# Graph-attention and slice-attention kernel: setting up the edge tiles' first and last nodes, and the ends of the blocks

## The chip, the cores and the metric

The kernel runs on one core of a Trainium2 chip. The metric is the device time of one execution in microseconds, from the profiler; lower is better. A core has five engines that run their own instruction streams and meet at semaphores: TensorE (PE: matmuls and turns), VectorE (DVE), ScalarE (ACT), GpSimd (POOL: here mostly indirect transfers) and SyncE (SP: transfers and waits). Transfers are issued from the queues of SP, ACT and POOL.

## The reference, cut to what matters

```python
def _gat_layer(h, W, attn_l, attn_r, bias, src, dst):
    feat = (h @ W.T).reshape(-1, H, HID)
    el = einsum('nhd,hd->nh', feat, attn_l)
    er = einsum('nhd,hd->nh', feat, attn_r)
    e = leaky_relu(el[src] + er[dst], 0.2)
    m = segment_max(e, dst, N)
    ex = exp(e - m[dst])
    a = ex / maximum(segment_sum(ex, dst, N)[dst], 1e-9)
    return relu(segment_sum(a[:, :, None] * feat[src], dst, N) + bias)
...
x = x + gnn(layernorm(x), ..., node_type_24, src, dst)   # label encoder, then two _gat_layer
x = x + ffn(layernorm(x))                                # attention over 64 slices, 8 heads
```

There are 6250 nodes with 256 features and 106,250 edges, sorted by `dst`.

## The kernel before

The edges are padded to `ET` = 832 tiles of 128. `build` (L1888 on) runs six blocks one after another: `constants_and_weights` (the first block), `encode`, `edges(c, 1)`, `edges(c, 2)`, `slice_sums` and the last block, which writes the output. Each is a `with nc.Block()`. At its end every engine drains, signals and waits until GpSimd, which collects the five signals, releases all; the profile puts these instructions on the line of the `with`: L138, L385, L779 (both edge stages), L1357 and L1661. GpSimd's own drain comes before it collects. Inside a block only semaphores order the engines; each engine's order is the order in which its function is written.

**The first block** loads the weights and prepares what the later blocks read. `src` and `dst` come as 832 rows of 128 numbers: six groups of 128 rows and a seventh of 64 (`src_i`, `dst_i`, both from ACT's queue, `src` ahead). VectorE makes floats of them, subtracts from each row of `dst` its first number (`rel_f`), and TensorE turns them tile by tile, 128 rows at once: seven pairs of turns into two PSUM banks in alternation, each pair cleared by two copies of VectorE (`c.idx`, `c.rel`, L261 and L262). The first and the last node of each tile, 832 numbers each, come as two transfers of single elements from `dst_seq` (`c.base`, `lasts`, L175). VectorE casts them (L254, L255), and TensorE spreads them by a matmul with one row of ones, the firsts to 128 partitions (`c.base_bc`), the lasts to the four heads (`ends`), which ScalarE copies out of PSUM. In TensorE's queue behind that stand the label table (L320), the attention columns of both layers (`gext`, L329; the vectors `al` and `ar` come in 16 transfers of 64 numbers, L182), the fused products of the two weight matrices (L336) and a bias (L341). VectorE waits for the attention columns, then splits the label table into three bf16 parts (L274 to L282), then compares firsts and lasts of neighbouring tiles (`same`, `c.single`, `c.go_on`, `c.pass_on`, L286 to L290) and the neighbours in `seq` (L292). SP issues the weights and clears the table `er_start1` in memory, and waits until all of that has landed.

**`encode`** runs over 49 tiles of nodes. GpSimd scatters each tile's four numbers by `dst` (L434) and at the end waits for all scatters.

**`edges`** runs twice over the 832 tiles, in batches of 32. For each tile GpSimd gathers the 128 rows of `src` from the table of features (L833); VectorE and TensorE weight and sum them. In the first of the two, GpSimd at the end scatters 49 more tiles (L843) and waits for them. At the start a stage loads `er_start` (L791) and one row (`first_row`, L822).

## Time and profile before

| | us |
|---|---|
| three runs | 3104.02, 3110.59, 3110.99 (median 3110.59) |
| profiled execution | 3106.86 |
| its span, first to last instruction | 3105.1 |
| first block, to the first load of the next | 58.31 |
| PE / DVE / ACT / POOL busy over the span | 2207.3 / 2171.8 / 1033.2 / 1871.3 |

Times in the trace count from the start of the span. A queue's own instructions (waits, drains, the issue of a transfer) have the engine's name with a q (SPq) and don't count as busy. The end of a matmul is modelled; starts are measured. A transfer's landing is the time from its issue to its semaphore.

### The profile page before, as it was taken

Reading aid. Unit: us, or ns where it says so; the run is one execution under the profiler, and the core shown is the slowest. Engines: PE = TensorE matmul, PEld = TensorE weight load, DVE = VectorE, ACT = ScalarE, POOL = GpSimd, SP = SyncE. Lnnn points to the kernel's source line nnn. Section 1 sums busy time; section 2 is a strip of 40 time slices with the busy share of each in tenths; the row PEclk is TensorE's granted clock in tenths of the full one; section 3 lists DMA queues with packets and bytes.
Section 4 is the critical chain, followed back from the end, with each engine's and each line's share of the span. In section 5 each row is a group of like instructions: output and inputs, shape, how many; then the busy total and the mean of one; then the engine's idle time right before and its main releaser. Section 6 shows DMA issues by size and latency. Waiting matters only on the chain. (4 is left out here: it accounts for less than half of the span.)

```text
span 3105.1 us, 59314 instructions
## 1 busy us (share of the span) xinstructions
PE 2207.3 (71%) x10986; PEld 1807.4 (58%) x10986; DVE 2171.8 (70%) x8187; ACT 1033.2 (33%) x2720; POOL 1871.3 (60%) x1979
## 2 busy tenths in 40 slices
PE   4999993466666666666683466666666666679999
PEld 2666662355566666556572456565655565556668
DVE  4777774577777777777772677777777777787742
ACT  1555551233333333333330233333333333344420
POOL 0222224777777777777746777777777777614433
PEclk8999996677777777777785677777778877789989
DMA  5111113444444444444424444444444444311204
GB/s 132 41 44 46 45 45 101 112 112 112 112 112 112 112 112 112 112 110 112 111 66 142 112 112 112 112 112 112 112 112 112 112 112 112 94 52 60 69 28 141
DMA packets 169348, 303.37 MB, mean 98 GB/s; under 512 B 46195, under 2 KB 111989, under 8 KB 168614
## 3 DMA queue, kind: packets, MB, share of 16 engines
q0 software_dynamic: 84864, 228.80, 27.6%
q1 hardware_dynamic: 79414, 71.24, 7.6%
q10 hardware_dynamic: 4848, 1.29, 0.3%
q14 instruction: 194, 1.59, 0.2%
q8 instruction: 28, 0.46, 0.1%
HBM read 268.08 MB, written 33.08 MB: 97 GB/s over the span
## 5 line engine op out<-in xcount | busy, mean ns | idle before, releaser
L833 POOL DMA_INDIRECT rows<-table,idx_now x1664 | 1581.3, 950 | 506.9 <-issue 475.8
L1272 PE MATMUL p_part<-window,scaled 128*128 128x128 f32 x6656 | 1249.3, 353 | 214.7 <-DVE scaled L1030 133.1
L1272 PEld LDWEIGHTS p_part<-window,scaled 128*128 128x128 f32 x6656 | 1119.3, 256 | 305.5 <-ACT acc L1167 163.3
L1167 ACT ACTIVATE acc<-p_part 128x254 f32 x1664 | 638.4, 384 | 1221.7 <-PE p_part L1272 1134.5
L1030 DVE TENSOR_TENSOR scaled<-rows,p_w 128x512 f32<-128x512 f32 x832 | 564.9, 679 | 55.2 <-ACT fades L1153 53.0
L1040 DVE SCALAR_TENSOR_TENSOR acc<-acc,fades,p_part 128x1 f32 x3328 | 553.9, 207 | 32.0 <-ACT acc L1167 26.0
L1026 DVE TENSOR_TENSOR window<-p_w,rel 128x256 f32<-128x256 f32 x832 | 348.4, 419 | 121.6 <-PE p_part L1272 69.1
L434 POOL DMA_INDIRECT er_start<-fe,start_i x49 | 49.3, 1006 | 311.1 <-DVE fe L519 311.1
L1223 PE MATMUL p_e<-ident,el 128*128 128x128 f32 x52 | 20.7, 397 | 302.0 <-ACT el L1143 302.0
L917 DVE TENSOR_TENSOR e<-p_e,er_now 128x128 f32<-128x128 f32 x52 | 15.2, 291 | 258.5 <-PE p_e L1223 258.5
L1223 PEld LDWEIGHTS p_e<-ident,el 128*128 128x128 f32 x52 | 8.7, 167 | 312.0 <-issue 312.0
L608 PE MATMUL p_z<-w1a,xnT 128*128 128x512 f32 x392 | 187.6, 601 | 0.5 <-ACT xnT L554 0.5
L625 PE MATMUL p_fe<-fused,yT 128*128 128x264 f32 x784 | 184.0, 388 | 2.6 <-ACT yT L569 2.6
L569 ACT ACTIVATE yT<-p_zT,ln_b,ln_g 128x128 f32<-128x128 f32 x392 | 147.8, 466 | 52.4 <-PE p_zT L617 52.4
L625 PEld LDWEIGHTS p_fe<-fused,yT 128*128 128x128 f32 x784 | 146.1, 191 | 25.9 <-ACT yT L569 2.8
L1451 POOL TENSOR_TENSOR low<-logit,top 128x512 f32<-128x512 f32 x49 | 51.1, 1044 | 166.9 <-DVE top L1413 166.9
L1143 ACT ACTIVATE el<-rows 128x128 f32<-128x128 f32 x52 | 16.1, 309 | 330.0 <-DMA rows<-table,idx_now 330.0
L1252 PE MATMUL p_w<-ident,weight 128*128 128x128 f32 x52 | 19.5, 374 | 135.9 <-DVE weight L1013 135.9
L608 PEld LDWEIGHTS p_z<-w1a,xnT 128*128 128x128 f32 x392 | 71.5, 193 | 67.3 <-issue 65.0
L426 POOL DMA_INDIRECT rows<-in_dst,tile_i x49 | 47.1, 962 | 84.0 <-DVE tile_i L470 70.0
L1539 PE MATMUL p_sum<-xm,sw 128*128 128x258 f32 (+1 forms) x392 | 94.3, 384 | 3.7 <-POOL sw L1443 3.6
L485 DVE BATCH_NORM_STATS2 st<-p_z 128x6 f32<-128x512 f32 x49 | 34.2, 699 | 86.6 <-PE p_z L609 86.6
(291 smaller groups left out, 2540.6 us busy)
## 6 DMA issues: line engine op xcount, KB each, us to landing
rows<-table,idx_now POOLq DMA_INDIRECT x1664
table<-fe SPq DMA_DIRECT2D x49, 132.0 KB, 1.8
table<-fe_next SPq DMA_DIRECT2D x49, 132.0 KB, 1.8
x_rows<-xm SPq DMA_DIRECT2D x49, 128.0 KB, 1.7
x<-x_rows SPq DMA_DIRECT2D x49, 128.0 KB, 2.2
x<-in_x SPq DMA_DIRECT2D x48, 128.0 KB, 2.1
jx<-in_x SPq DMA_DIRECT2D x48, 128.0 KB, 2.2
out<-y SPq DMA_DIRECT2D x48, 128.0 KB, 1.7
```

What stands on the lines that cost most here:

```text
L434: nc.gpsimd.indirect_dma_start(out=d["er_start1"], out_offset=bass.IndirectOffsetOnAxis(ap=start_i[q][0:n, :], axis=0), in_=fe[q][0:n, D + ...
L569: a = A(yT[q][:, k * P:(k + 1) * P], p_zT[:, h, i * P:(i + 1) * P], ACT.Relu, bias=c.ln_b[:, k:k + 1], scale=c.ln_g[:, k:k + 1])
L608: M(p_z[q][:, h, :], xnT[q][:, k * P:(k + 1) * P], c.w1a[:, k, cols], start=k == 0, stop=False)
L625: m = M(p_fe[:, 0:ROW], yT[q][:, k * P:(k + 1) * P], c.fused[:, k, :], start=k == 0, stop=k == 7)
L833: nc.gpsimd.indirect_dma_start(out=rows[q][:, s, :], out_offset=None, in_=d[f"table{layer}"], in_offset=bass.IndirectOffsetOnAxis(ap=idx_n ...
L1026: V.tensor_tensor(window[:, slot(q, p)], iota[by].unsqueeze(1).broadcast_to([P, 2, P]), c.rel[:, bass.ds(2 * k, 2)].unsqueeze(2).broadcast ...
L1030: V.tensor_tensor(scaled[:, slot(q, p)].rearrange("p u (h f) -> p u h f", h=HEADS), rows[q][:, 2 * p:2 * p + 2, 0:D].rearrange("p u (h f) ...
L1040: o = V.scalar_tensor_tensor(out=col, in0=col, scalar=fades[q][:, a, s:s + 1], in1=p_part[s % RING][:, a * P:a * P + 1], op0=ALU.mult, op1 ...
L1167: A(c.acc[:, :, bass.ds(at[s % 8] + 1, P - 1)], p_part[s % RING][:, 0:2 * P].rearrange("p (a n) -> p a n", a=2)[:, :, 1:P], ACT.Copy).then ...
L1272: m = M(p_part[s % RING][:, a * P:(a + 1) * P], scaled[:, at, s % 2, a * P:(a + 1) * P], window[:, at, s % 2, :], start=True, stop=True)
L1451: nc.gpsimd.tensor_tensor(low[q][:], logit[q][:], wide(top[q][:]), ALU.subtract).then_inc(low_ready, 1)
L1539: m = M(p_sum[s][:, 0:D + 2], sw[q][0:n, s * P:(s + 1) * P], xm[0:n, j % XM, :], start=j == 0, stop=j == NT - 1)
```

## The change

The transfers of single elements for firsts and lasts are gone. VectorE multiplies the identity by a column of each tile group of `dst_f` (the first column for `firsts`, the last for `lasts`), which gives diagonal tiles, and TensorE spreads each by three matmuls with a square of ones. `dst` is loaded first, by SP, ahead of the weights; ACT loads `src` alone, the attention vectors follow in 8 transfers of two columns, then `seq`. The index turns come after the spreads: four tiles to a bank, `rel` first, into four banks; ScalarE copies out `rel`, VectorE `idx`. Two of those banks (0 and 1) are the label table's, so TensorE waits before it for `idx` and for ScalarE's second `rel` copy. `c.base` is cast from the first row of `c.base_bc`. Of the five comparisons VectorE does two ahead of the attention columns, and GpSimd the other three, each waiting for the one before. And all six blocks are opened with `no_gpsimd_drain=True`: GpSimd's drain at the end of a block is left out, its part in collecting and releasing stays.

```diff
--- before.py
+++ after.py
-        lasts = sb("lasts", [1, ET], I32)
-        base_f = sb("base_f", [1, ET])
...
+        firsts = sb("firsts", [P, 7, P])
+        lasts = sb("lasts", [P, 7, P])
+        ones = sb("ones", [P, P])
...
+        def edges_of(t, n, eng, done):
+            eng.dma_start(t[:, 0:WHOLE, :], d[n][0:WHOLE * P, :].rearrange("(g p) e -> p g e", p=P)).then_inc(done, 16)
+            eng.dma_start(t[0:LEFT, WHOLE, :], d[n][WHOLE * P:ET, :]).then_inc(done, 16)
+
+        with nc.Block(no_gpsimd_drain=True) as block:
...
+                edges_of(dst_i, "dst", sp, dst_in)
@@ -164,23 +171,18 @@
             def _(act):
-                rest_of = ET - WHOLE * P
...
+                edges_of(src_i, "src", act, src_in)
+                act.wait_ge(pool_done, 2)
...
-                    for t, at in ((c.base, 1), (lasts, P)):
-                        act.dma_start(t[:], bass.AP(dst_at.tensor, dst_at.offset + at, [[0, 1], [P, ET]])).then_inc(rows_in, 16)
+                    for i in range(2):
+                        for j, a in enumerate(("al", "ar")):
+                            for u in range(2):
+                                to = attn[i][u * HID:(u + 1) * HID].rearrange("p k a -> p (k a)")
+                                at = HEADS * j + u
+                                act.dma_start(to[:, at:at + 11:10], d[f"{a}{i + 1}"].rearrange(
+                                    "(k u) f -> u f k", u=2)[u]).then_inc(attn_in, 16)
+                    dst_at = d["dst_seq"]
                     act.dma_start(seq[:], bass.AP(dst_at.tensor, dst_at.offset, [[EPP, P], [1, EPP + 1]])).then_inc(seq_in, 16)
...
+                act.wait_ge(p_step, pe_at["rel0"])
+                A(c.rel[:, 0:512], pm[7][:], ACT.Copy).then_inc(a_step, 1)
+                act.wait_ge(p_step, pe_at["rel4"])
+                A(c.rel[:, 512:ET], pm[1][:, 0:ET - 512], ACT.Copy).then_inc(a_step, 1)
                 for k in range(8):
...
+                    ins.then_inc(pool_done, 1)
+                    pool.wait_ge(pool_done, n[0])
+
+                G = nc.gpsimd
+                pool.wait_ge(equal, 2)
+                link(G.tensor_tensor(same[:, 1, :], same[:, 0, :], c.single[:], ALU.mult))
+                link(G.tensor_scalar(c.go_on[:], same[:, 0, :], -1.0, BIG, ALU.add, ALU.mult))
+                link(G.tensor_scalar(c.pass_on[:], same[:, 1, :], -1.0, BIG, ALU.add, ALU.mult))
+
             @block.vector
             def _(dve):
...
@@ -243,24 +262,35 @@
-                dve.wait_ge(edges_in, 16 * 4)
...
+                groups = ((P, slice(0, WHOLE), P), (LEFT, slice(WHOLE, WHOLE + 1), LEFT))
+                dve.wait_ge(dst_in, 16 * 2)
+                for rows, gs, _ in groups:
                     link(V.tensor_copy(dst_f[0:rows, gs, :], dst_i[0:rows, gs, :]))
+                for t, e in ((firsts, 0), (lasts, P - 1)):
+                    for rows, gs, cols in groups:
+                        n_g = gs.stop - gs.start
+                        link(V.tensor_tensor(t[0:rows, gs, 0:cols],
+                                             c.ident[0:rows, 0:cols].unsqueeze(1).broadcast_to([rows, n_g, cols]),
+                                             dst_f[0:rows, gs, e:e + 1].broadcast_to([rows, n_g, cols]), ALU.mult))
+                    v_at["firsts" if e == 0 else "lasts"] = n[0]
+                for rows, gs, _ in groups:
                     link(V.tensor_tensor(rel_f[0:rows, gs, :], dst_f[0:rows, gs, :],
                                          dst_f[0:rows, gs, 0:1].broadcast_to([rows, gs.stop - gs.start, P]), ALU.subtract))
-                dve.wait_ge(rows_in, 16 * 2)
-                link(V.tensor_copy(base_f[:], c.base[:]))
-                link(V.tensor_copy(lasts_f[:], lasts[:]))
...
+                v_at["rel"] = n[0]
+                dve.wait_ge(src_in, 16 * 2)
+                for rows, gs, _ in groups:
+                    link(V.tensor_copy(src_f[0:rows, gs, :], src_i[0:rows, gs, :]))
+                v_at["src"] = n[0]
+                dve.wait_ge(p_step, pe_at["src0"])
+                link(V.tensor_copy(c.idx[:, 0:512], pm[6][:]))
+                dve.wait_ge(p_step, pe_at["src4"])
+                link(V.tensor_copy(c.idx[:, 512:ET], pm[0][:, 0:ET - 512]))
+                v_at["idx"] = n[0]
+                dve.wait_ge(a_step, act_at["base"])
+                link(V.tensor_copy(c.base[:], c.base_bc[0:1, :]))
+                dve.wait_ge(a_step, act_at["ends"])
+                for to, e in ((same[:, 0, :], 0), (c.single[:], 1)):
+                    V.tensor_tensor(to, c.base_bc[0:HEADS, :], ends[:, e:e + ET], ALU.is_equal).then_inc(equal, 1)
...
                 for rr in range(3):
                     link(V.tensor_copy(c.label_rows[32 * rr:32 * rr + 32, :], parts[32 * rr:32 * rr + 32, rr, :]))
 
-                dve.wait_ge(a_step, 2)
-                first, last, before = c.base_bc[0:HEADS, :], ends[:, 1:ET + 1], ends[:, 0:ET]
-                link(V.tensor_tensor(same[:, 0, :], first, before, ALU.is_equal))
-                link(V.tensor_tensor(c.single[:], first, last, ALU.is_equal))
-                link(V.tensor_tensor(same[:, 1, :], same[:, 0, :], c.single[:], ALU.mult))
-                link(V.tensor_scalar(c.go_on[:], same[:, 0, :], -1.0, BIG, ALU.add, ALU.mult))
-                link(V.tensor_scalar(c.pass_on[:], same[:, 1, :], -1.0, BIG, ALU.add, ALU.mult))
                 dve.wait_ge(seq_in, 16)
...
@@ -300,19 +323,21 @@
-                    rows = min(P, ET - g * P)
-                    pe.wait_ge(v_step, v_at["rel6" if g == 6 else "rel0"])
-                    if g >= 2:
-                        pe.wait_ge(v_step, v_at[f"turn{g - 2}"])
-                    q = pm[6 + g % 2]
-                    T(q[:, 0:rows], src_f[0:rows, g, :], c.ident[0:rows, 0:rows])
-                    done(T(q[:, 256:256 + rows], rel_f[0:rows, g, :], c.ident[0:rows, 0:rows]))
-                pe.wait_ge(v_step, v_at["rows"])
-                M(pm[2][:], one_row[:], base_f[0:1, 0:512], start=True, stop=True)
-                done(M(pm[3][:, 0:ET - 512], one_row[:], base_f[0:1, 512:ET], start=True, stop=True))
-                M(pm[4][0:HEADS, :], one_row[:, 0:HEADS], lasts_f[0:1, 0:512], start=True, stop=True)
-                done(M(pm[5][0:HEADS, 0:ET - 512], one_row[:, 0:HEADS], lasts_f[0:1, 512:ET], start=True, stop=True))
+                for t, at, m in ((firsts, 2, P), (lasts, 4, HEADS)):
+                    pe.wait_ge(v_step, v_at["firsts" if at == 2 else "lasts"])
+                    M(pm[at][0:m, :], ones[:, 0:m], t[:, 0:4, :].rearrange("p g e -> p (g e)"), start=True, stop=True)
+                    M(pm[at + 1][0:m, 0:2 * P], ones[:, 0:m], t[:, 4:6, :].rearrange("p g e -> p (g e)"), start=True,
+                      stop=True)
+                    done(M(pm[at + 1][0:m, 2 * P:ET - 512], ones[0:LEFT, 0:m], t[0:LEFT, WHOLE, 0:LEFT], start=True, stop=True))
+                for t, banks, after in ((rel_f, (7, 1), "rel"), (src_f, (6, 0), "src")):
+                    pe.wait_ge(v_step, v_at[after])
+                    for half in range(2):
+                        for g in range(4 * half, min(7, 4 * half + 4)):
+                            rows = min(P, ET - g * P)
+                            m = T(pm[banks[half]][:, g % 4 * P:g % 4 * P + rows], t[0:rows, g, :], c.ident[0:rows, 0:rows])
+                        done(m)
+                pe.wait_ge(v_step, v_at["idx"])
+                pe.wait_ge(a_step, act_at["rel4"])
                 pe.wait_ge(emb_in, 16 * 6)
                 pe.wait_ge(table_in, 16 * 3)
                 for h in range(2):
@@ -320,9 +345,9 @@
                         m = M(pm[h][0:96, :], emb3[:, k].rearrange("p r q -> p (r q)"), w1b[:, k, h * 512:(h + 1) * 512],
+                pe.wait_ge(a_step, act_at["ends"])
                 for i in range(2):
                     for k in range(2):
                         for o in range(2):
@@ -331,12 +356,12 @@
...
                               start=cc == 0, stop=cc == 1)
                     done(m)
-                pe.wait_ge(v_step, max(v_at["le2_bw"], v_at["turn6"]))
+                pe.wait_ge(v_step, v_at["le2_bw"])
                 for cc in range(2):
...
@@ -382,7 +407,7 @@
-        with nc.Block() as block:
+        with nc.Block(no_gpsimd_drain=True) as block:
...
```

The same edit is made at L776, L1354 and L1658 of the kernel before.

TensorE's queue in the first block, before, from the seventh pair of turns on (`pm` are the PSUM banks):

```order
L309 MATMUL pm<-ident,src_f 128x64
L310 MATMUL pm<-ident,rel_f 128x64
L312 MATMUL pm<-base_f,one_row 128x512
L313 MATMUL pm<-base_f,one_row 128x320
L314 MATMUL pm<-lasts_f,one_row 4x512
L315 MATMUL pm<-lasts_f,one_row 4x320
L320 MATMUL pm<-w1b,emb 96x512 x4
L329 MATMUL pm<-attn,gw 128x8 x8
```

and the same queue now, from its first matmul:

```order
L328 MATMUL pm<-firsts,ones 128x512
L329 MATMUL pm<-firsts,ones 128x256
L331 MATMUL pm<-firsts,ones 128x64
L328 MATMUL pm<-lasts,ones 4x512
L329 MATMUL pm<-lasts,ones 4x256
L331 MATMUL pm<-lasts,ones 4x64
L337 MATMUL pm<-ident,rel_f 128x128 x6
L337 MATMUL pm<-ident,rel_f 128x64
L337 MATMUL pm<-ident,src_f 128x128 x6
L337 MATMUL pm<-ident,src_f 128x64
L345 MATMUL pm<-w1b,emb 96x512 x4
L354 MATMUL pm<-attn,gw 128x8 x8
```

The spreads moved from behind the turns to the front of the queue, and the turns of `rel` and `src` are no longer mixed.

VectorE's queue at the end of the first block, before, from the last step of the table's split:

```order
L280 CAST parts<-table 96x1024
L282 COPY label_rows<-parts 32x1024 x3
L286 TENSOR_TENSOR same<-base_bc,ends 4x832
L287 TENSOR_TENSOR single<-base_bc,ends 4x832
L288 TENSOR_TENSOR same<-same,single 4x832
L289 TENSOR_SCALAR go_on<-same 4x832
L290 TENSOR_SCALAR pass_on<-same 4x832
L292 TENSOR_TENSOR not_start<-seq 128x832
L293 COPY first_id<-seq 128x1
```

and now, from the casts of `idx` on:

```order
L285 CAST idx<-pm 128x512
L287 CAST idx<-pm 128x320
L290 CAST base<-base_bc 1x832
L293 TENSOR_TENSOR same<-base_bc,ends 4x832
L293 TENSOR_TENSOR single<-base_bc,ends 4x832
L295 COPY le_bw<-le_b 128x256
L299 COPY gext<-pm 128x2x8 x2
L304 TENSOR_TENSOR table<-pm,b_bc 96x512 x2
```

Two comparisons moved ahead of the attention columns (`gext`); three left VectorE, and the table's split is followed by `not_start` and `first_id` at once.

ScalarE's queue at the start of the block, before:

```order
L169 DMA src_i<-in_src 128x6x128
L171 DMA src_i<-in_src 64x128
L169 DMA dst_i<-in_dst 128x6x128
L171 DMA dst_i<-in_dst 64x128
L175 DMA base<-in_dst_seq 1x832x1
L175 DMA lasts<-in_dst_seq 1x832x1
L176 DMA seq<-in_dst_seq 128x833
```

and SyncE's now:

```order
L141 DMA dst_i<-in_dst 128x6x128
L142 DMA dst_i<-in_dst 64x128
L150 DMA w1b<-in_le_W1T 128x1024 x2
L151 DMA b_bc<-in_le_b 96x1024
L154 DMA gw<-in_W 128x256
```

`dst` moved from the third and fourth place of ScalarE's queue to the first two of SyncE's, ahead of the label weights `w1b`.

## Rows read from the trace of the kernel before

**Rows 1.** Page, costliest groups: out<-in, count, busy us, mean ns, idle before us, releaser.

```profile
L833 POOL DMA_INDIRECT rows<-table,idx_now x1664 | 1581.3, 950 | 506.9 <-issue 475.8
...
L1451 POOL TENSOR_TENSOR low<-logit,top 128x512 f32<-128x512 f32 x49 | 51.1, 1044 | 166.9 <-DVE top L1413 166.9
```

**Rows 2.** Gathers of L833 in one stretch: us, busy (count), clock, DMA share, GB/s.

```profile
2200.00:2705.00 505.00, 382.20 (x404) 0.76 0.42 112
```

**Rows 3.** Line L385, end of `encode`: ns min/median/max, first and last start us.

```profile
L385 SPq DRAIN  x1: 7/7/7, 496.5 to 496.5; - x1
...
L385 POOLq DRAIN  x1: 8065/8065/8065, 499.1 to 499.1; - x1
...
L385 DVEq EVENT_SEMAPHORE  x1: 21/21/21, 507.3 to 507.3; - x1
```

**Rows 4.** Ends of both edge stages (L779), the first start and the last.

```profile
L779 DVEq DRAIN  x2: 228/338/447, 1643.4 to 2755.7; - x2
...
L779 SPq DRAIN  x2: 7/110/213, 1645.7 to 2629.4; - x2
...
L779 POOLq DRAIN  x2: 6665/13662/20658, 1652.1 to 2690.0; - x2
```

**Rows 5.** End of the first block (L138).

```profile
L138 POOLq DRAIN  x1: 6969/6969/6969, 4.3 to 4.3; - x1
...
L138 SPq COMPARE_BRANCH  x1: 33/33/33, 33.3 to 33.3; - x1
```

**Rows 6.** End of the slice sums (L1357).

```profile
L1357 POOLq DRAIN  x1: 1164/1164/1164, 2986.3 to 2986.3; - x1
...
L1357 ACTq DRAIN  x1: 627/627/627, 2990.0 to 2990.0; - x1
```

**Rows 7.** DMA issues, 0 to 60 us: KB each, median us to landing.

```profile
src_i<-in_src ACTq DMA_DIRECT2D x1, 32.0 KB, 6.9
```

**Rows 8.** First block in time: start us, us, engine, line, out<-in, idle before.

```profile
1.27 0.58 ACTq L171 DMA_DIRECT2D src_i<-in_src  x1
...
2.67 0.84 ACTq L171 DMA_DIRECT2D dst_i<-in_dst  x1
...
14.08 0.56 DVE L248 CAST src_f<-src_i 128x768 f32<-128x768 int32 x1 [8.63 <-DMA dst_i<-in_dst]
...
15.27 0.96 DVE L250 TENSOR_TENSOR rel_f<-dst_f 128x768 f32<-128x768 f32 x1
...
16.61 0.42 PE L310 MATMUL pm<-ident,rel_f 128*128 128x128 f32 x1
...
16.82 0.42 PE L309 MATMUL pm<-ident,src_f 128*128 128x128 f32 x1
...
25.53 0.58 DVE L254 CAST base_f<-base 1x832 f32<-1x832 int32 x1 [8.48 <-DMA lasts<-in_dst_seq]
...
30.96 2.07 PE L312 MATMUL pm<-base_f,one_row 1*128 1x512 f32 x2
...
36.88 5.78 PE L320 MATMUL pm<-w1b,emb 128*96 128x512 f32 x8
...
41.64 0.16 PEld L320 LDWEIGHTS pm<-w1b,emb 128*96 128x96 f32 x1 [0.27 <-issue]
...
42.07 0.19 PEld L329 LDWEIGHTS pm<-attn,gw 128*128 128x128 f32 x1 [0.27 <-issue]
...
43.56 0.17 DVE L269 COPY gext<-pm 128x16 f32<-128x16 f32 x1 [11.62 <-PE pm L329]
...
52.14 1.01 DVE L286 TENSOR_TENSOR same<-base_bc,ends 4x832 f32<-4x832 f32 x1
...
52.50 0.39 ACT L196 ACTIVATE bias<-pm 128x264 f32<-128x264 f32 x1 [0.50 <-PE pm L341]
...
56.51 1.02 DVE L292 TENSOR_TENSOR not_start<-seq 128x832 f32<-128x832 int32 x1
...
58.31 0.33 SPq L394 DMA_DIRECT2D x<-in_x  x1
```

More of the change, by code:

```diff
@@ L226, in _ @@
                 V.memset(ends[:, 0:1], -1.0)
-                V.memset(one_row[:], 1.0).then_inc(v_step, 1)
+                V.memset(ones[:], 1.0).then_inc(v_step, 1)
                 n[0] += 1
@@ L250, in _ @@
+                for rows, gs, _ in groups:
                     link(V.tensor_tensor(rel_f[0:rows, gs, :], dst_f[0:rows, gs, :],
                                          dst_f[0:rows, gs, 0:1].broadcast_to([rows, gs.stop - gs.start, P]), ALU.subtract))
-                    v_at[f"rel{gs.start}"] = n[0]
-                dve.wait_ge(rows_in, 16 * 2)
-                link(V.tensor_copy(base_f[:], c.base[:]))
-                link(V.tensor_copy(lasts_f[:], lasts[:]))
-                v_at["rows"] = n[0]
@@ L257, in _ @@
-                for g in range(7):
-                    rows = min(P, ET - g * P)
-                    dve.wait_ge(p_step, pe_at[f"turn{g}"])
-                    q = pm[6 + g % 2]
-                    link(V.tensor_copy(c.idx[:, g * P:g * P + rows], q[:, 0:rows]))
-                    link(V.tensor_copy(c.rel[:, g * P:g * P + rows], q[:, 256:256 + rows]))
-                    v_at[f"turn{g}"] = n[0]
+                v_at["rel"] = n[0]
+                dve.wait_ge(src_in, 16 * 2)
+                for rows, gs, _ in groups:
+                    link(V.tensor_copy(src_f[0:rows, gs, :], src_i[0:rows, gs, :]))
@@ L333, in _ @@
                 for k in range(8):
-                    pe.wait_ge(a_step, 2 if k < 2 else k + 1)
+                    pe.wait_ge(a_step, act_at["rel4" if k < 2 else f"fused{k - 2}"])
                     for cc in range(2):
@@ L383, in encode @@
         free_x, counted, zeroed = sems(nc, ctx, "free_x", "counted", "zeroed2")
-        with nc.Block() as block:
+        with nc.Block(no_gpsimd_drain=True) as block:
             @block.sync
@@ L777, in edges @@
         HELD = 2 * DUOS_HELD
-        with nc.Block() as block:
+        with nc.Block(no_gpsimd_drain=True) as block:
             @block.sync
@@ L1355, in slice_sums @@
         STEPS = range(-LEAD, NT + 1)
-        with nc.Block() as block:
+        with nc.Block(no_gpsimd_drain=True) as block:
             @block.sync
@@ L1659, in twos @@
             return t.rearrange("p (s u g) -> p s u g", u=2, g=SG)
-        with nc.Block() as block:
+        with nc.Block(no_gpsimd_drain=True) as block:
             @block.gpsimd
```

38 lines of the change are left out of this document (12 added, 26 removed).

## The prediction

> **What bounds the kernel now.** I read first the page's costliest groups, then the block ends (the instructions that the profile puts on the lines of the `with` statements), then the first block in order of time. The two edge stages are most of the time, and GpSimd paces them: 1664 gathers of 950 ns each on average [rows 1], and late in the second stage 404 of them in 505 us, 1.25 us each, at 946 ns [rows 2]. The change touches no gather, scatter or matmul there. It touches two other things, and in both a reader should look for the one engine that comes last.
>
> The first is the block end. All five engines meet there, so the last to arrive sets the time. At the end of `encode` SyncE has drained at 496.5, GpSimd begins its drain only at 499.1, and that drain lasts 8065 ns; the release is at 507.3 [rows 3]. At the end of the first edge stage SyncE is ready at 1645.7 and GpSimd's drain runs 6665 ns from 1652.1 [rows 4]. All engines but GpSimd stand idle in both.
>
> The second is the first block, 58.31 us long [rows 8]. Its path is a chain: the element-wise row load `lasts` lands before 25.53, the index turns follow, at 30.96 TensorE spreads the two rows, at 36.88 comes the label table, at 43.56 VectorE takes the first attention columns, it then splits the table until 52.14, runs five comparisons until 56.51 and two last steps, and the block is left at 58.31 [rows 8].
>
> **The drains.** Six are taken out. Two are on the path: 8.07 us and 6.67 us [rows 3, 4]. In both GpSimd has already waited on its scatters' semaphores, so nothing is in flight that the next block would have to wait for instead; next late there is GpSimd itself, which arrives at 499.1 and 1652.1, still 2.6 and 6.4 us behind SyncE, so the whole duration goes. Sum: 14.7 us. Four are covered. In the first block the drain ends at 4.3 + 7.0 = 11.3, when SyncE still waits until 33.3 [rows 5]. After the second edge stage it runs 20.66 us from 2690.0, to 2710.7, while VectorE works until 2755.7 [rows 4]. After the slice sums it ends at 2987.5 and ScalarE drains at 2990.0 [rows 6]. In the last block GpSimd has no transfers and SyncE's stores end after it. These four I cost at nothing. If the cover went they would cost nothing either, since they are gone.
>
> **The first block, step by step.** *Loads.* `dst` moves from behind `src` on ScalarE's queue to the head of SyncE's. The nearest row is `src`, which stood at the head of a queue: its last part was issued at 1.27 and landed 6.9 us later, 8.2 [rows 7, 8]. `dst` was cast at 14.08, when it had landed [rows 8]; that is the other bound. I take 8.2, because the place in the queue is the same. SyncE's weights all go two issues later, about 0.6 us each by the tail's row [rows 8]; SyncE was done at 33.3 [rows 5], so about 34.5 now, to be compared with the end below. The two row loads of 832 single elements leave, and with them the wait until 25.53.
>
> *VectorE.* Two whole casts and their wait took 14.08 to 15.27, 0.6 each; the subtraction with a broadcast operand took 0.96 [rows 8]. The new products with the identity have that form and width. With the narrow 64-row pieces at an estimated 0.3: casts 0.9, firsts 1.3, so firsts at 8.2 + 2.2 = 10.4; lasts at 11.7, `rel_f` at 13.0, `src_f` at 13.9.
>
> *TensorE.* Each new spread has the same 832 columns, now with 128 rows instead of one. Base and lasts took 30.96 to 36.88, 2.96 us each [rows 8]: base at 13.4, lasts at 16.4. Fourteen turns follow at 0.21 us from start to start [rows 8]: 19.4, the first `src` bank at 18.8. ScalarE evacuates `rel` beside this. VectorE's two bank casts of `idx`, 832 columns: between 0.58 (the cast of one 832 row) and 1.01 (a comparison of 832 columns) [rows 8] plus a second start, I take 1.2, and the second must wait for the last turn: 20.3. Here the change adds a wait: the label table needs banks 0 and 1 back, so it queues behind `idx` and ScalarE's `rel`. It starts at 20.3, not at 36.88.
>
> *The table.* Four 512-column matmuls and the step to the first attention columns took 36.88 to 43.56, 6.7 us [rows 8]. Within it the pace changed: the spreads before it ran 1664 columns in 5.92 us, which is 0.91 us for each of a 512-column matmul's two passes, and weight loads at 41.64 and 42.07 are 0.43 apart [rows 8], the two levels of the clock, 1.2 and 2.4 GHz. So 6.7 is a mixture: all slow 7.3 + 1.5 = 8.8, all fast 3.4 + 1.5 = 4.9. TensorE is about as long busy before the table as it was, so I keep 6.7: first attention columns at 27.0, bounds 25.2 and 29.1.
>
> *The rest.* From there to the last label row VectorE's chain is unchanged, 43.56 to 52.14, 8.6 us. The five comparisons, 52.14 to 56.51, leave the tail. What follows took 56.51 to 58.31, 1.8 us [rows 8]. Release at 27.0 + 8.6 + 1.8 = 37.4, against 58.31: 20.9 us gained, 18.8 to 22.8 by the bounds of the table.
>
> *Where the comparisons go.* Two are done by VectorE before the attention columns: 20.3 + 0.6 for the cast of `base` + 2 × 1.0 = 22.9, inside its wait until 27.0. Three go to GpSimd: a 128x512 product of two inputs takes 1044 ns there [rows 1], 1.7 us by columns for 832, three of them 5.1: done at 28.0, under the 37.4. They cost nothing unless GpSimd took over 4.8 us for each. ScalarE's last copy was at 52.50 + 0.4, 9.3 us after the attention columns [rows 8], so 36.3 now, one microsecond under the end; SyncE is at 34.5. Next late are these two, so a faster VectorE would gain at most 3 us more.
>
> **Sum.** 20.9 + 8.1 + 6.7 = 35.7 us. The profiled execution took 3106.86 us (span 3105.1), 3.73 under the median of the three runs shown, 3110.59; these spread over 7 us. From the profiled run the sum gives 3071.2, from the median 3074.9. I forecast 3071.
>
> **Rivals.** *The drains' time does not go.* SyncE's drain takes 7 ns [rows 3], GpSimd's 8 us, and these come when the scatters are already counted as landed; it may be work inside GpSimd that its next transfer then has to wait for. For it: nothing in the rows says what GpSimd does in these 8 us. Against it: the covered drains differ from 1.2 to 20.7 us [rows 4, 6] and the gathers in one stage follow each other at 1.25 us with no such pause [rows 2]. Only the first block gains: 3106.9 − 20.9 = 3086. The Trainium skill (VectorE: DVE Perf Modes, The DRAIN you can't avoid) says of the drains of pre- and postamble that they are about 12 ns on all five engines; by it the removal would be worth nothing and the time is this rival's, SyncE's 7 ns agree, and GpSimd's 8065 ns do not.
>
> *`dst` does not land sooner.* All transfers share the same DMA engines; if the other queue gives `dst` only its earlier issue, 2.67 − 1.27 = 1.4 us [rows 8], it lands at 12.7 and the block ends 4.5 us later: 3075.7. For it: transfers are under way until 33.3 [rows 5]. Against it: `src`, first in its queue, landed 6 us before `dst` behind it [rows 7, 8]. The Trainium skill (DMA: Bandwidth & Descriptors, Issuing engines are not separate DMA queues) states this rule, that issuing on several engines saves only the issue; the trace speaks rather for the place in the queue.
>
> *TensorE stays slow.* If the slow level lasts through the block, the table ends at 29.1 and the fused products and bias, about 8 us of TensorE within the 9.3 to ScalarE's last copy, take twice as long: 29.1 + 9.3 + 8 + 0.5 = 46.9, a gain of 11.4 + 14.8 = 26.2: 3080.7. For it: more short starts with gaps. Against it: the spreads now use all 128 rows and run without a gap.
>
> *Slower.* Without the drains GpSimd's transfers may cost more each, for instance if the drain puts the descriptor space back to a clean start. The edge stages would show it at once, since gathers pace both. It decides from 35.7 us / 1664 = 21 ns for each gather, 2.3% of 946; at twice that the time is 3142. Against it: over 800 gathers after a drain they still take 946 ns, as the mean of all [rows 1, 2], so no start is worth anything.
>
> **How the numbers follow.** Forecast 0.64, drains 0.12, `dst` 0.12, slow TensorE 0.08, slower 0.04. Forecast's own spread: 2 us for the table, 3.5 us for the runs, and a few us if `dst` lands before 8.2. The range 3060 to 3084 holds the forecast, `dst` and slow TensorE; left out are 0.16. About 0.3%, 9 us, is what a measurement can tell from no change, and all cases but the last lie beyond it, one only if it comes with a second: faster 0.92, same 0.05, slower 0.03.
>
> **What would show it.** Release of the first block at 36 to 39 us; firsts multiplied from about 9 us; the table from about 20. At the two block ends no GpSimd drain, and the next stage's first load within 0.3 us of the last scatter's wait. Gathers still 946 ns. A pause of several us before `first_row` would be the first rival, firsts after 14 us the second, weight loads of the table and of `fused` at the slow pace the third, gathers above 967 ns the last. The prediction is wrong if the first block is left after 42 us, or if the stages from `encode` on, without their ends, change in length by over 5 us.

## The result, and the profile after

The changed kernel took 3065.97 us (median of 4 runs, 3063.06 to 3067.51) against 3110.79 us for the kernel before on the same chip (4 runs, 3104.02 to 3111.34): a ratio of 0.986, with a 95% interval of 0.9843 to 0.9877, or 44.8 us less. On a second chip it was 3061.07 against 3099.55 us, 0.9874, interval 0.9859 to 0.9889, or 38.5 us less. The profiled execution took 3063.06 us, span 3060.9, where the one before had 3106.86 and 3105.1. The two spans differ by 44.2 us, and the stretches between the block ends show where (us, read from the traces):

| stretch | before | after | difference |
|---|---|---|---|
| first block, to the first load of x | 58.3 | 31.7 | -26.6 |
| encode, until GpSimd has nothing left to do | 440.8 | 438.8 | -2.0 |
| end of encode | 8.2 | 0.1 | -8.1 |
| first edge stage, until GpSimd has nothing left | 1144.8 | 1143.0 | -1.8 |
| its end | 6.8 | 0.0 | -6.8 |
| second edge stage | 1097.2 | 1097.6 | +0.4 |
| slice sums | 234.7 | 236.0 | +1.3 |
| last block | 114.3 | 113.7 | -0.6 |

The first block of the changed kernel in order of time (start us, us, engine, line, operation, out<-in, and in brackets the idle time before it and what ended it); these rows answer to [rows 8]:

```profile
1.25 0.55 SPq L142 DMA_DIRECT2D dst_i<-in_dst  x1
...
5.73 0.81 DVE L268 CAST dst_f<-dst_i 128x768 f32<-128x768 int32 x2 [0.15 <-DMA dst_i<-in_dst]
6.58 1.21 DVE L272 TENSOR_TENSOR firsts<-ident,dst_f 128x768 f32<-128x768 f32 x2
7.82 1.21 DVE L272 TENSOR_TENSOR lasts<-ident,dst_f 128x768 f32<-128x768 f32 x2
...
7.94 2.05 PE L328 MATMUL pm<-firsts,ones 128*128 128x512 f32 x2 [7.94 <-DVE firsts L272]
...
9.78 1.06 PE L329 MATMUL pm<-firsts,ones 128*128 128x256 f32 x2
...
12.98 0.60 PE L329 MATMUL pm<-lasts,ones 128*4 128x256 f32 x2
...
13.70 1.08 PE L337 MATMUL pm<-ident,rel_f 128*128 128x128 f32 x7
...
15.47 0.69 DVE L285 CAST idx<-pm 128x512 int32<-128x512 f32 x1 [4.27 <-PE pm L337]
...
16.74 3.67 PE L345 MATMUL pm<-w1b,emb 128*96 128x512 f32 x8 [0.96 <-DVE idx L287]
...
19.37 1.94 POOL L229 TENSOR_TENSOR same<-same,single 4x832 f32<-4x832 f32 x1 [13.84 <-DVE single L293]
...
19.89 1.58 DVE L295 COPY le_bw<-le_b 128x256 f32<-128x256 f32 x1 [0.60 <-DMA le_b<-in_le_b]
...
21.50 0.17 DVE L299 COPY gext<-pm 128x16 f32<-128x16 f32 x1
...
29.90 1.03 DVE L315 TENSOR_TENSOR not_start<-seq 128x832 f32<-128x832 int32 x1
30.25 0.39 ACT L202 ACTIVATE bias<-pm 128x264 f32<-128x264 f32 x1 [0.50 <-PE pm L366]
...
31.73 0.33 SPq L419 DMA_DIRECT2D x<-in_x  x1
```

What to see: `dst` is cast at 5.73 instead of 14.67. TensorE begins at 7.94, and its two 256-column pieces take 1.06 us among the firsts and 0.60 among the lasts, so its clock rose from 1.2 to 2.4 GHz within the spreads. The pace of the matmuls tells the level here: the granted clock of the profile reads 1.00 in this whole stretch, also while a pass of 512 columns takes 0.9 us instead of 0.43. The table starts at 16.74 instead of 36.88, the first attention columns come at 21.50 instead of 43.56, and nothing stands between the label rows and `not_start`. ScalarE is done 0.3 us before VectorE's last step.

The end of `encode` (instructions on the block's line), and GpSimd in order of time at the end of the first edge stage; these answer to [rows 3, 4]:

```profile
L410 SPq DRAIN  x1: 7/7/7, 467.8 to 467.8; - x1
...
L410 POOLq EVENT_SEMAPHORE  x2: 17/17/17, 470.5 to 470.6; - x2
...
1610.00 1.56 POOL L868 DMA_INDIRECT er_start<-fe_next,start_next  x1 [0.30 <-issue]
1614.53 0.99 POOL L847 DMA_INDIRECT first_row<-table,first_id  x1 [2.97 <-DVE idx_now L923]
...
L858 POOL DMA_INDIRECT rows<-table,idx_now x1664: 942/946/2252, 472.7 to 2658.8; - x185
```

GpSimd arrives at 470.5, still 2.7 us after SyncE, and the block is left with it. In the next stage `first_row` comes 3 us after the end of GpSimd's last scatter (its landing, the release and VectorE's `idx_now` lie between), where it was 9.8 us before, and the gathers keep their 946 ns (minimum, median, maximum in the last row).

### The profile page after: what moved, and what is told of

It is laid out like the page before. It is cut to its first block and busy times, and to the rows that moved or that the text cites. A ratio compares the mean times of both kernels' runs of the same rounds, so it can differ in the third digit from the quotient of the medians.

```text
span 3060.9 us, 59315 instructions
## 1 busy us (share of the span) xinstructions
PE 2188.7 (72%) x10990; PEld 1793.5 (59%) x10990; DVE 2168.1 (71%) x8175; ACT 1033.2 (34%) x2722; POOL 1874.1 (61%) x1982
## 5 line engine op out<-in xcount | busy, mean ns | idle before, releaser
L1277 PEld LDWEIGHTS p_w<-ident,weight 128*128 128x128 f32 x52 | 8.2, 158 | 154.4 <-issue 154.4
L1556 PE MATMUL bank<-wc,x2T 128*128 128x512 f32 x196 | 94.5, 605 | 0.6 <-ACT x2T L1506 0.5
```

Source lines behind the costliest of these rows:

```text
L1556: m = M(p_l[:], x2T[j % 2][:, k, :], c.wc[:, k, :], start=k == 0, stop=k == 1)
```

## The experiments

Where a run has one execution only, I read the stretch in its trace and not its time, since executions of one kernel differ by some 5 us (below).

**1. The drains alone.** The kernel before, with this on its five blocks:

```diff
-        with nc.Block() as block:
+        with nc.Block(no_gpsimd_drain=True) as block:
```

> The kernel before with the drains of all five blocks taken out and its first block as it was. Theory (the drains at the ends of encode and of the first edge stage are on the path and nothing takes their place): 8.1 + 6.7 = 14.8 us less than before, about 3096 against 3110.8; the first block is left at 58 us as before, the block ends of encode and of the first edge stage take under 0.5 us after the last engine arrives, the gathers stay at 946 ns. Rival (the time of the drains comes back as a pause of GpSimd): 3111, with several us between the release and the first row load of the next stage. Rival (without drains each gather is dearer): a median gather over 950 ns and both edge stages longer by more than 5 us.

Measured: 3095.65 us (6 runs) against 3105.15 (9 runs), ratio 0.9962, interval 0.9949 to 0.9974, which is 8 to 16 us less. The first load of x came at 59.2. At the end of `encode` and at the next `first_row`:

```profile
L385 POOLq EVENT_SEMAPHORE  x2: 17/17/17, 500.4 to 500.5; - x2
...
1643.49 1.57 POOL L843 DMA_INDIRECT er_start<-fe_next,start_next  x1 [0.30 <-issue]
1648.03 0.98 POOL L822 DMA_INDIRECT first_row<-table,first_id  x1 [2.98 <-DVE idx_now L898]
...
L205 POOL TENSOR_SCALAR_AFFINE_SELECT ident<-ident 128x128 f32<-128x128 f32 x1 | 0.3, 287 | 0.3 <-POOL ident L203 0.3
...
L833 POOL DMA_INDIRECT rows<-table,idx_now x1664: 942/949/2566, 502.6 to 2695.2; - x185
```

Both waits are gone and no pause has come in their place, so the rival "the time does not go" falls. The gain in the medians is 9.5 us and not 14.8, though 14.8 lies in the interval, and the gathers' median is 949 instead of 946 ns, which is what the rival with dearer gathers said, at a fraction of the size. But the identity's select, 1.5 us after the start and ahead of anything that the change touches, took 287 ns here and 285 before, 284 after. So GpSimd was slower from the first microseconds of this profiled execution. Experiments 5, 6 and 11 bear on it.

**2. The first block alone.** The changed kernel with the drains back, the same lines the other way.

> The changed kernel with the drains back in all five blocks. Theory (two gains that add): the first block is left at about 31.7 us as in the changed kernel, 26.6 us sooner than before, the two drains cost 8.1 + 6.7 us again: about 3081 to 3084, 27 to 30 us under the kernel before. Rival (the drains were part of the gain of the first block, because its own GpSimd drain of 7 us from 4.3 us sat ahead of something): the first block is left later than 33 us. Rival (the 2 + 1.8 us that encode and the first edge stage lost besides their ends belong to the drains): they stay at 440.6 and 1143.9 us here; if they belong to the new first block (a clock that is high sooner), encode is at about 438.6 here too.

Measured: 3077.65 us against 3105.15 on the same chip, ratio 0.9907, interval 0.989 to 0.9924. The first load of x came at 32.5. Ratios 1 and 2 multiply to 0.9869, between the 0.986 and the 0.9874 of the whole change: the two parts are separate gains. Until GpSimd had nothing left, encode took 438.8 us here too, with all drains in place, so its 2 us do not come from the drains. They do not come from the shorter first block either: in experiments 4 and 6, with a first block as short, encode took 441.6 and 441.7. The drains of the first block and of encode:

```profile
L144 POOLq DRAIN  x1: 546/546/546, 24.2 to 24.2; - x1
...
L410 POOLq DRAIN  x1: 8058/8058/8058, 471.2 to 471.2; - x1
```

The first is new: at 4.3 us the same drain took 6969 ns [rows 5]; at 24.2, when GpSimd's plain loads had long landed, it took 546.

**3. `dst` behind `src` again**, on ScalarE's queue:

```diff
-                edges_of(dst_i, "dst", sp, dst_in)
...
                 edges_of(src_i, "src", act, src_in)
...
+                edges_of(dst_i, "dst", act, dst_in)
```

> The changed kernel with dst put back behind src on ScalarE's queue; SyncE starts with the weights. Theory (the place in the queue sets when dst lands): dst lands at 10 to 14 us instead of 5.7, the products with the identity start that much later, and the first block is left at 36 to 40 us instead of 31.7: about 3070 to 3074 on this chip where the changed kernel has 3066. Rival (a queue gives only its earlier issue): dst lands 1.4 us later, at 7.1, and the block is left at 33: 3067.

```profile
1.88 0.72 ACTq L141 DMA_DIRECT2D dst_i<-in_dst  x1
...
13.84 0.81 DVE L268 CAST dst_f<-dst_i 128x768 f32<-128x768 int32 x2 [8.24 <-DMA dst_i<-in_dst]
...
38.86 0.33 SPq L419 DMA_DIRECT2D x<-in_x  x1
```

`dst` was issued 1.1 us later and landed 8.1 us later, and the block was left 7.1 us later. So the earlier issue alone does not explain it; the place does. The Trainium skill (DMA: Bandwidth & Descriptors, Issuing engines are not separate DMA queues) says that issuing on several engines saves only the issue; this run does not agree, 8.1 us against 1.1. What the place consists of is left open: here `dst` stands behind `src` in its own queue, and the first weights of SyncE's queue are issued ahead of it as well.

**4. One drain put back where GpSimd has no transfers**, at the end of the slice sums (`no_gpsimd_drain` taken off L1382).

> The changed kernel with one drain put back, at the end of the slice sums, a block in which GpSimd issues no transfer. Theory A (a drain pays for transfers issued since the last drain, however long ago): with no drain before it, it takes at least the 6.7 to 8.1 us of the two on the path, up to 20 us and more, instead of 1.16 us, ends after ScalarE has drained 2.5 us behind its old end, and the kernel is 3 us or more longer. Theory B (it pays for what GpSimd did in its own block): 1.2 us, covered, and no change.

```profile
L1382 POOLq DRAIN  x1: 6401/6401/6401, 2949.7 to 2949.7; - x1
...
L1382 ACTq DRAIN  x1: 627/627/627, 2953.4 to 2953.4; - x1
```

With a drain behind the second edge stage this one took 1164 ns [rows 6]; without it, 6401, though the last gather had started at 2665.6, 284 us earlier. It ended at 2956.1, 2.1 us after ScalarE, which is the price here, less than the 3 us expected. Theory A holds, with 6.4 us just under its 6.7: the drain pays for what earlier blocks left, however long that has been done, and it is not a wait for data in flight. In `encode` and the two edge stages GpSimd's work is indirect transfers alone, so I put the price down to these. That fits experiments 1 and 6: where every scatter was already counted, the drain was left out and its time did not come back.

**5 and 6. The whole change, and the whole change with the two drains of the path**, on one chip. 6 has `no_gpsimd_drain` taken off L410 and L804.

> The changed kernel unchanged, on the same chip as the next three, as their measure. GpSimd's own instructions differ by 0.3 to 1% between executions from the first one on (the identity's select took 284 ns in two profiles and 287 in three, the median gather 946 and 949 ns with it). Theory (that is a spread of executions, and the drains are worth their whole 14.8 us): this kernel is 14 to 16 us under the one with the two drains of the path put back, 42 to 46 under the kernel before. Rival (without drains gathers are 3 ns dearer, 1664 x 3 ns = 5 us given back): 9 to 11 us under it, 38 to 41 under the kernel before.

> The changed kernel with the drains put back only at the ends of encode and of the first edge stage, the two on the path; the other three blocks stay without. Theory (two on the path, the others covered): 8.1 + 6.7 us over the changed kernel of the same chip, and about 29 us under the kernel before, as with all of them put back (27.5 there). Rival (the covered drains cost something too): clearly under 27 us gained no longer holds, it gains 31 or more against the kernel before. Gathers at a median of 946 ns in this one and 949 in the changed kernel would speak for dearer gathers, the same level in both against it.

Measured: 3061.07 us (4 runs, 3059.85 to 3063.31) and 3074.37 us (5 runs, 3071.73 to 3077.44), the kernel before 3099.55 (9 runs). The two drains cost 13.3 us in the medians; in the trace of 6 they last 8.6 and 6.7. The first of them, and GpSimd around the second:

```profile
L410 POOLq DRAIN  x1: 8562/8562/8562, 472.9 to 472.9; - x1
...
1621.26 1.56 POOL L868 DMA_INDIRECT er_start<-fe_next,start_next  x1 [0.30 <-issue]
1632.51 0.99 POOL L847 DMA_INDIRECT first_row<-table,first_id  x1 [9.70 <-DVE idx_now L923]
```

The median gather was 946 ns in both, with drains and without. The gain of 6 against the kernel before is 25 us, not more than the 27.5 with all drains in place (experiment 2, another chip), so the covered drains cost nothing that these runs can tell; in the trace of experiment 2 each of them ends before the last engine arrives.

**7. TensorE warmed up.** Three matmuls of zeros from 3 us on:

```diff
+                pe.wait_ge(v_step, 1)
+                for w in (512, 512, 256):
+                    M(pm[6][:, 0:w], zeros[:, 0:P], zeros[:, 0:w], start=True, stop=True)
                 pe.wait_ge(pool_done, 4)
```

> The changed kernel with three matmuls of zeros (512, 512 and 256 columns) on TensorE from about 3 us on, so that the spreads of base and lasts find it at its fast clock. Theory A (TensorE's clock sets the first block): spreads at about half their 3.4 + 2.3 us, the label table starts at 13.7 instead of 16.7 and the block is left at about 28.7 instead of 31.6. Theory B (the loads of the folded weights, which VectorE waited for until 19.89 us, are next late): the spreads and the table are sooner by about 3 us, the first attention columns come within 1 us of 21.5 as before, and the block is left at 30.6 to 31.6. If the clock does not rise sooner: nothing changes.

```profile
8.13 1.10 PE L331 MATMUL pm<-firsts,ones 128*128 128x512 f32 x2 [0.57 <-DVE firsts L272]
...
14.58 3.67 PE L348 MATMUL pm<-w1b,emb 128*96 128x512 f32 x8 [0.95 <-DVE idx L287]
...
19.38 0.87 DVE L295 COPY le_bw<-le_b 128x256 f32<-128x256 f32 x1 [2.26 <-DMA le_b<-in_le_b]
...
20.58 0.17 DVE L299 COPY gext<-pm 128x16 f32<-128x16 f32 x1 [0.33 <-PE pm L357]
21.50 8.77 PE L364 MATMUL pm<-gext,le 128*128 128x264 f32 x32
...
31.97 0.33 SPq L422 DMA_DIRECT2D x<-in_x  x1
```

The spread took 1.10 instead of 2.05 us and the table came 2.2 us sooner. Then VectorE waited 2.3 us for the folded weights' loads (theory B), the attention columns came 0.9 us sooner, and the block was left no sooner: the fused products took 8.77 instead of 7.37 us. The clock shows why: from 20 to 25 us the granted clock was 0.66, and 1.00 in the changed kernel. And encode took 443.8 us instead of 438.8. In the stretch from 50 to 55 us, after and here (us, busy time and count of PE, PEld, DVE, ACT and POOL, granted clock, DMA share, GB/s):

```profile
50.00:55.00 5.00, 5.00 (x19) 2.83 (x18) 2.96 (x8) 2.78 (x9) 0.94 (x1) 1.00 0.04 13
```

```profile
50.00:55.00 5.00, 5.00 (x13) 2.66 (x12) 2.48 (x9) 3.08 (x9) 0.94 (x1) 0.50 0.04 13
```

TensorE had worked 6.35 us of the first ten instead of 2.06, and now had half the clock in a stretch of `encode` where the changed kernel had all of it. Stretches at the lower level are nothing special early in `encode`: the changed kernel has 0.50 from 35 to 40 us, and experiments 4, 6 and 11 have 0.66 to 0.77 from 50 to 55. But the twelve other profiled executions have 438.6 to 441.7 us for `encode`, and 443.8 lies outside them. It is one execution, so that the early speed was given back there is likely and not shown.

**8. Fewer empty instructions ahead of the gathers**:

```diff
                             if s % 4 == 0:
                                 pool.wait_ge(scaled_ready, b * DUOS + s // 2 + 2)
-                            pool.nop(nofuse=True)
+                                pool.nop(nofuse=True)
```

> The changed kernel without the empty instruction ahead of three in four gathers, those that wait for nothing. Gathers pace both edge stages: 1.25 us from start to start, 0.95 of it busy and 0.30 in between. Theory (the empty instruction is part of the 0.30): the gap falls by 0.02 to 0.06 us for 1248 gathers, 25 to 75 us less. Rival (the 0.30 is the start of the transfer itself): gaps stay at 0.30, same time within 3 us. Rival (GpSimd is not what paces): the gaps fall, the waits on VectorE grow by as much, same time.

```profile
2300.14 0.95 POOL L858 DMA_INDIRECT rows<-table,idx_now  x1 [0.30 <-issue]
2301.39 0.94 POOL L858 DMA_INDIRECT rows<-table,idx_now  x1 [0.30 <-issue]
```

3061.51 us (4 runs) beside 3061.07, the gap still 0.30: no change. The empty instruction is not part of the gap, as the first rival said; what the gap consists of stays open, and so does what the second rival would do if it fell.

**9. The two rows loaded element by element again**, and spread from one row each:

```diff
+                    for t, at in ((c.base, 1), (lasts, P)):
+                        act.dma_start(t[:], bass.AP(d["dst_seq"].tensor, d["dst_seq"].offset + at, [[0, 1], [P, ET]])).then_inc(rows_in, 16)
...
+                dve.wait_ge(rows_in, 16 * 2)
+                link(V.tensor_copy(base_f[:], c.base[:]))
+                link(V.tensor_copy(lasts_f[:], lasts[:]))
...
+                for t, at, m in ((base_f, 2, P), (lasts_f, 4, HEADS)):
+                    M(pm[at][0:m, :], ones[0:1, 0:m], t[0:1, 0:512], start=True, stop=True)
```

> The changed kernel with the two rows loaded element by element again (832 single elements each, on ScalarE's queue behind src) and spread from one row; dst stays at the head of SyncE's queue. Theory (the landing of these loads held up the block before): they took 16.2 and 21.2 us from issue to landing there, so they land at 19 to 25 us here, the spreads, which stand ahead of the turns on TensorE, start then instead of at 7.9, and the first block is left at 41 to 46 us instead of 31.5. Rival (dst alone brought the gain): they land before 12 us in the quieter queue and the block is left within 4 us of 31.5.

```profile
21.16 0.58 DVE L282 CAST base_f<-base 1x832 f32<-1x832 int32 x1 [12.34 <-DMA lasts<-in_dst_seq]
...
28.40 1.84 PE L335 MATMUL pm<-ident,rel_f 128*128 128x128 f32 x7
...
32.66 5.34 PE L343 MATMUL pm<-w1b,emb 128*96 128x512 f32 x8 [0.65 <-DVE idx L288]
...
49.31 0.33 SPq L417 DMA_DIRECT2D x<-in_x  x1
```

This is the largest single piece: 17.6 us, though `dst` landed as early as in the changed kernel (cast at 5.85). It is more than the 9.5 to 14.5 us expected, because the price comes twice: TensorE begins at 22.50 instead of 7.94, and after spreads of one row the turns (1.84 instead of 1.08 us each set) and the first part of the table still run at the lower level of the clock.

**10. All five comparisons back on VectorE's tail**, none on GpSimd:

```diff
-                pool.wait_ge(equal, 2)
-                link(G.tensor_tensor(same[:, 1, :], same[:, 0, :], c.single[:], ALU.mult))
...
+                link(V.tensor_tensor(same[:, 1, :], same[:, 0, :], c.single[:], ALU.mult))
...
                 dve.wait_ge(seq_in, 16)
```

> The changed kernel with all five comparisons on VectorE behind the label rows, as before, none on GpSimd. Theory (they stand on the tail of VectorE's chain): the first block is left 4.4 us later, at 35.8 to 36. The copy le2_bw, which took 1.58 us beside GpSimd's two-input product, takes 0.29 again; if that copy was on the path, 1 us of the 4.4 comes back: 34.7. Rival (another engine ends the block, ScalarE at 30.7): under 2 us later.

```profile
19.26 0.29 DVE L288 COPY le_bw<-le_b 128x256 f32<-128x256 f32 x1 [1.26 <-DMA le_b<-in_le_b]
...
22.02 0.17 DVE L292 COPY gext<-pm 128x16 f32<-128x16 f32 x1 [2.46 <-PE pm L353]
...
30.60 1.01 DVE L309 TENSOR_TENSOR same<-base_bc,ends 4x832 f32<-4x832 f32 x1
...
34.97 1.03 DVE L314 TENSOR_TENSOR not_start<-seq 128x832 f32<-128x832 int32 x1
...
36.79 0.33 SPq L418 DMA_DIRECT2D x<-in_x  x1
```

The block was left 5.1 us later: 4.37 for the comparisons, and 0.7 because the table started at 17.45 instead of 16.74, ahead of anything moved. The copy `le2_bw` took 0.29 again and gave back no more than 0.2 (4.57 instead of 4.76 us from the table to the attention columns): VectorE then waited 2.5 us for TensorE.

**11. The turns in pairs again**, all copies on VectorE:

```diff
-                for t, banks, after in ((rel_f, (7, 1), "rel"), (src_f, (6, 0), "src")):
...
+                for g in range(7):
+                    rows = min(P, ET - g * P)
+                    if g >= 2:
+                        pe.wait_ge(v_step, v_at[f"turn{g - 2}"])
```

> The changed kernel with the turns as before: seven pairs of idx and rel in two banks, all fourteen copies on VectorE, 0.33 us from start to start, 4.9 us in all; base and lasts are spread first as in the changed kernel. Theory A (the turns are on the path): VectorE has the indices at about 19.4 instead of 16.7, the table and the comparisons follow later, and the first block is left 1.5 to 3 us later, 33 to 34.5. Theory B (the loads of the folded weights, landed at 19.4 to 19.9, are later anyway): within 0.7 us of 31.5.

```profile
17.76 3.67 PE L342 MATMUL pm<-w1b,emb 128*96 128x512 f32 x8
...
18.39 0.22 DVE L285 COPY rel<-pm 128x64 f32<-128x64 f32 x1
...
32.90 0.33 SPq L416 DMA_DIRECT2D x<-in_x  x1
...
L207 POOL TENSOR_SCALAR_AFFINE_SELECT ident<-ident 128x128 f32<-128x128 f32 x1 | 0.3, 287 | 0.3 <-POOL ident L205 0.3
...
L855 POOL DMA_INDIRECT rows<-table,idx_now x1664: 945/949/2527, 476.3 to 2668.2; - x185
```

VectorE was done with the turns at 18.61 instead of 16.69, but the table, which here need not wait for the index casts, started only 1.0 us later, and the block was left 1.2 us later; 0.4 of that is `dst`, cast at 6.16 here instead of 5.73. The banks of four are worth some 0.8 us: nearer to theory B. The prices of experiments 3, 9, 10 and 11 add up to some 30 us, more than the 26.6 gained, because each was taken alone and they share waits.

The two last rows bear on what experiment 1 left open: without any drain, select and gathers go together, 287 with 949 ns here and 284 with 946 in experiment 10, on one chip and in one series. In all thirteen profiles GpSimd has one of two speeds: a select of 284 or 285 ns with gathers of 946 (nine), or 287 with 949 (experiments 1, 3, 4 and 11). The two edge stages, without their drains, take 2238 to 2242 us with the first and 2245 to 2247 with the second. VectorE's clear of `acc` takes 1765 ns in all thirteen, so this is GpSimd's and not the whole core's. The select comes before any drain, so a missing drain cannot have slowed it; what sets the speed is not known.

## Why the prediction was right, point by point

**Forecast 3071, measured 3066.** The mechanism held in each part; the first block gained 5.7 us more than its sum. In gains the forecast was 35.7 us, and 44.8 were measured (44.2 between the two profiled executions) and 38.5 on the second chip. That the number came within 5 us is in part luck: I subtracted from the profiled execution, a quick one of its kernel; from the median the same sum gave 3074.9, 9 us off.

- *Drains, 8.1 + 6.7.* Right in both terms: 8.1 and 6.8 in the traces, 13.3 between experiments 5 and 6. Next late was GpSimd itself, as said. The four covered ones were worth nothing that shows (experiment 6). The reason that I gave against the rival, drains that differ from 1.2 to 20.7 us, was weak. The 20.66 us began at 2690.0 with gathers still running (the last one started at 2704.0), so the drain itself took some 5.7 of them. What a drain pays for is told by experiment 4.
- *`dst` at 8.2.* Too late by 2.5 us: 5.73. The step was to take `src`'s landing in [rows 7] as the price of a place at the head. But `src` stood there with `dst` right behind it in the same queue. In the three traces with that order (before, experiments 1 and 3) its last part landed 6.9, 7.3 and 7.0 us after its issue; in the ten others, without `dst` behind it, 4.6 to 5.5. So it was an upper row, and I had put no lower bound under it.
- *Firsts, spreads, turns: 8.2 to 20.3, 12.1 us.* Measured 5.73 to 16.74, 11.0. The products took 2.2 as predicted; base 3.4 instead of 3.0, lasts 2.3 instead of 3.0, turns 2.1 instead of 3.0. The last two were shorter because the clock had risen within the spreads.
- *The table, 6.7.* Mis-sized by 1.9: 4.76, just under the 4.9 that I had as its all-fast end. The step that failed is "TensorE is about as long busy before the table as it was". As long busy is not the same: the spreads now have 128 rows. With these the clock rose 5 us after TensorE's start (within `lasts`, 12.9). With one row, from 22.50 in experiment 9 and without a gap either, it was still at the lower level when the second set of turns ended at 32.0, and the table took 5.34 us of TensorE. I had the 128 rows in hand, against the third rival, and did not carry them into the term. That the rows make the difference is argued: no run changes them alone.
- *The rest, 8.6 + 1.8.* Measured 10.23 from the attention columns to the load of x, against 10.4.
- *Comparisons.* Off the path as said, worth 4.4 (experiment 10). GpSimd took 1.94, 0.88 and 0.87 us, 3.7 instead of the 5.1 estimated, far under the 4.8 each from which it would have mattered.
- *Next late.* ScalarE ended 1 us under the end in the sum, 0.3 us in the trace. SyncE was at 27.5, not 34.5: it is not what bounds. What I had not named is the loads of the folded weights: in the four traces where VectorE waited for them (the changed kernel and experiments 6, 7 and 10) it had them at 19.1 to 19.9, and the attention products could start at 20.25 at the earliest by the table. In experiment 7, 2 us won ahead of them brought 0.9 and then nothing.

**Rivals.** *The drains' time does not go*: no (1, 6). *`dst` does not land sooner*: no; experiment 3 puts a price of 7.1 us on the place. *TensorE stays slow*: no, the opposite. *Slower by dearer gathers*: 949 against 946 ns is 3 of the 21 ns from which it decides, and it goes with GpSimd's speed from the start of the execution.

**What would have shown it.** The block was left at 31.7, outside the 36 to 39 that I named, on the good side; the table started at 16.7 and not at about 20. The stages from `encode` on, without their ends, changed by 2.7 us together, under the 5 that I allowed. Of these, 2.0 are in `encode`, whose length is 438.6 to 441.7 in all profiles but that of experiment 7; they lie in the spread of executions, and so does the rest. `first_row` came 0.9 us after the release and not within 0.3: it waits for VectorE's `idx_now`.

## What to carry to other kernels

Look at the block's own lines in a profile: a drain of GpSimd after indirect transfers took 6.4 to 8.6 us here, also long after the last transfer, and it is paid in full where GpSimd is the last engine to arrive. Here every transfer was already counted by a semaphore, and the drain could be left out at no later price. In a set-up block, ask first which load the chain hangs on and whether it can be worked out from a tile that lands early: here two rows of 832 single elements cost more than all the arithmetic that replaced them. And before speeding an engine up, look who waits next: 2 us won by a warmed TensorE met loads that landed at 19.4 us and slower fused products, and the block ended no sooner.

## What the runs showed of the hardware

- GpSimd's drain: 8058 to 8562 ns at the end of `encode`, 6665 and 6670 after the first edge stage, 6401 when the last indirect transfer was 284 us past, 1164 when a drain stood between and no transfer followed, 546 after plain loads alone that had landed. The Trainium skill (VectorE: DVE Perf Modes, The DRAIN you can't avoid) gives about 12 ns for the boilerplate drains of pre- and postamble on all engines. The drains at these block ends are others: SyncE's take 7 ns, but at the end of `encode` in the changed kernel ScalarE's took 2484 and TensorE's 3802. So that figure is no price for them, and my use of it in the prediction was too wide.
- A copy of 128x256 on VectorE within SBUF ended only after GpSimd's instruction where that one had started first. It took 0.29 us with GpSimd idle (experiment 10) and 0.27 when it started 0.16 us ahead of GpSimd's product (experiment 9); 1.58 when it started 0.52 us into GpSimd's 1.94 us product (done at 21.47, the product at 21.31), 1.81 when it started 0.28 us into it (experiment 6), and 0.87 beside a 0.88 us step (experiment 7, done at 20.25, the step at 20.11).
- GpSimd's indirect gathers come at two speeds 0.3% apart, 946 and 949 ns, one for a whole execution; the edge stages follow by some 5 us. In these thirteen profiles the duration of one GpSimd instruction near the start (284 or 285 against 287 ns) tells which one it is.
- TensorE's clock. When the first matmuls were spreads of 128 rows, the pace doubled some 3 us (experiment 3) to 6 us (experiment 2) after TensorE's start; after 4.5 us of matmuls of zeros (experiment 7) the spreads ran at the upper level from the first. After 9.5 us of one-row spreads and turns it was still at the lower (experiment 9). With 6.35 us of matmuls in the first 10 instead of 2.06, the granted clock was 0.66 from 20 to 25 us and 0.50, the lower level, from 50 to 55, where it had been 1.00 in both, and `encode` took 5 us more. This is one execution, and I did not test it further.
